# Moving the last down products and gates of passes 0 to 2 into the next pass, on one bank

## The chip, the cores and the metric

The kernel runs on one core of a Trainium2 chip, in one launch. The metric is the device time of one execution in microseconds. A core has a matrix engine (TensorE, PE in the profile; PEld is its weight load), a vector engine (VectorE, DVE), ScalarE (ACT), GpSimd (POOL), and SyncE (SP), which here issues DMAs. Each engine works through its own instructions in order; semaphores tie the engines together. PE writes its results into eight PSUM banks.

## The reference

A batch of 4 goes through three layers. What is computed for each batch:

```python
h = tok(x)                      # patches, rfft and a linear map, 64 channels
h = concatenate([h, txt])       # 1056 tokens of 64 channels
h = h + attn(layernorm(h))      # attention 1: full, relative bias, one head
h = h + ffn(layernorm(h))       # attention 2: causal, 4 heads of 16; then experts

# inside ffn, after attention 2 (x = x + y @ wo.T):
flat = rmsnorm(x, ln2_w)
probs = softmax(flat @ router_w.T); tp, ti = top_k(probs, 2)
weights = one_hot(ti) * tp / sum(tp)
for e in range(8):
    hh = silu(flat @ w1[e].T) * (flat @ w3[e].T)     # 170 hidden
    out = out + weights[:, e:e+1] * (hh @ w2[e].T)   # "down" and "gate"
return x + out
```

## The kernel before

**Tiles.** The 1056 tokens are nine tiles: eight of 128 and one of 32. The 8 x 170 hidden rows of the experts are 11 chunks (`NC`). The "up" step `("up", t, c)` computes chunk c of both up matrices for three tiles of tokens at once (t = 0, 1, 2); ACT takes the silu, DVE the product into `hid`. The down products of a tile are 11 matmuls (`down_piece`, one for each chunk) that accumulate all experts' outputs in one bank, 512 columns. When the eleventh is done, DVE's `gate_tile` multiplies the bank by the gates into `gated` (L1434), sums over experts into `gsum` (L1437), and adds `base`, the residual, into `res` (L1440). SP sends `res` to memory when six tiles of the batch are done, and the rest when nine are.

**The order.** All engines follow one list of steps, `ORDER`, in which the steps of neighbouring batches are mixed by hand. Two helpers build it. `place(main, (steps, places), ...)` puts each step of a side list before the step of the main list that its place names; `spread` mixes two lists evenly. A pass b consists of these stages: the second attention of batch b, mixed with the first attention of batch b + 1 (`A12`, whose late part is only the first attention; steps `S1`, `T1`, `E1`, `V1`, `O1` for scores, maxima's turn, exponentials' scores, product with V, output, and `S2` to `O2` for the second); the *middle* (`A12[LAST_A2:]`, 47 steps), into which `Y_MID` is placed (attention output split, transposes `turn4`, product `wo`, mean square `rmsa`, scaling `rmsb`, `turn5`, `router`) and the token products of batch b + 2 (`TOK_X`); and the *experts* (`MOE`, 33 up steps, then `MOE_END`, 11 groups of three down products), into which the end of the first attention's block (`X_END`), the heads of the next second attention (`HEADS`), and the preparation of batch b + 2 (`TOK_HEAD`, `TOK_TAIL`, with the steps `split1` and `stack1`) are placed. The last pass has only the second attention, `Y_MID` and the experts.

**Down products.** Those of tiles 0 to 5 run within the up steps of t = 1 and 2. Those of tiles 6 to 8 are `MOE_END`, behind the last up step. Two banks serve them: tile i has bank 4 + i % 2, so bank 4 and bank 5 alternate. Before a tile's first product PE waits until the gate of the tile before the last is done:

```python
w, dst, r = tokens(i), bank[4 + i % 2], rows_of(c)
if c == 0:
    if i >= 2:
        pe.wait_ge(s_res, NT * b + i - 1)
```

Bank 4 is otherwise that of the second attention's output (`V2`, `X2`), and bank 5 that of the first's (`V1`).

**Other engines.** In `rmsa` POOL computes the gain product, the root, and `base` for all nine tiles in one instruction (L1116), after a wait until the outputs of the pass before have left. `stack1` is six groups of transposes on PE, each copied out of one of two banks by ACT; `split1` is ACT casts and two DVE differences (L1256, L1257) ahead of it.

Of the kernel before, what the change touches and what calls it, by code (L numbers as in the profile page):

```python
# [22 lines left out]
ALU = mybir.AluOpType  # L23
# [9 lines left out]
P = 128  # L33
# [32 lines left out]
def pair(n):  # L66


    return n % 3 if n < NC else n % 2
# [136 lines left out]
START_AT = [5, 7, 8, 10, 12, 13, 15, 16, 16, 16, 16, 16, 16]  # L206
A12_END = A12[:LAST_A2] + place(A12[LAST_A2:], (Y_MID, MID_AT))
A12_TOK = A12[:LAST_A2] + place(A12[LAST_A2:], (Y_MID, MID_AT), (TOK_X, TOK_AT))

# [4 lines left out]
def of_pass(b, steps):  # L214


    return [[(e[0], 0 if e[0] in SETUP else b + SHIFT.get(e[0], 0)) + e[1:] for e in s] for s in steps]


ORDER = of_pass(-2, [[("fold", 0)]] + TOK_X + place(TOK_HEAD + TOK_TAIL, (WEIGHTS, WEIGHTS_AT)))  # L220
ORDER += of_pass(-1, A1 + place(X_END + HEADS, (TOK_X + TOK_HEAD + TOK_TAIL, START_AT)))
for _b in range(B - 2):
    ORDER += of_pass(_b, A12_TOK + place(MOE + MOE_END, (X_END + HEADS, X_AT), (TOK_HEAD + TOK_TAIL, NEXT_AT)))
ORDER += of_pass(B - 2, A12_END + place(MOE + MOE_END, (X_END + HEADS, X_AT)))
ORDER += of_pass(B - 1, A2 + Y_MID + MOE + MOE_END)


class Plan:
# [5 lines left out]
    def __init__(self, order):  # L234
# [7 lines left out]
        for at, s in enumerate(order):  # L242
# [20 lines left out]
            if kind == "up":  # L263
                nu += 1
                for k in range(2):
                    up_in[2 * pair(i * NC + s[3]) + k] = nu
            if kind == "down" and (i + 1) % NC == 0:
                down_in[4 + (2 * CHUNK_TILES + i // NC) % 2] = NT * b + 2 * CHUNK_TILES + i // NC + 1
            if kind in self.JOBS:
# [13 lines left out]
def program(nc, A, out):  # L283
    ctx = ExitStack()
    with ctx:
# [23 lines left out]
        scale = sb("scale", [P, 1])  # L309
        dft = sb("dft", [2 * NFREQ, PATCH])  # L310
        w_tok = sb("w_tok", [P, HALF, 2, C])
# [25 lines left out]

        h1, xl, x1, base, res = (sb(n, [P, NT, C]) for n in ("h1", "xl", "x1", "base", "res"))
        stat_y = sb("stat_y", [P, 8, NT])
# [27 lines left out]
        w_raw = hidf[0:2 * NFREQ, 0:C * C].rearrange("p (o c) -> p o c", o=C)  # L367
        nat = hidf[:, C * C:C * C + NWT * P].rearrange("p (k c) -> p k c", k=NWT)
        ptf = pt[:, :, :].rearrange("p a b -> p (a b)")
        c2 = ptf[0:C, 0:ROWS]  # L370
# [63 lines left out]

        plan = Plan(ORDER)

        def taken(eng, name, b, k):
# [4 lines left out]
        with nc.Block() as block:  # L442
# [52 lines left out]
            def _(pe):  # L495
# [249 lines left out]
                def up(b, t, c):  # L745


                    n, (a, z), r = t * NC + c, chunk_cols(t), rows_of(c)
                    if n == 0:
                        pe.wait_ge(s_red, plan.scores["up", b])  # L750
                        pe.wait_ge(s_exp, plan.exps["up", b])
                    if n == 2:
                        pe.wait_ge(s_ao2, NT * (b + 1))
                        pe.wait_ge(s_ao1, NT * min(b + 2, B))
                    last_use = max((m for m in range(n) if pair(m) == pair(n)), default=None)
                    if last_use is not None:
                        pe.wait_ge(s_u, 3 * NC * b + last_use + 1)
                    for k, first in ((0, W_ONE), (1, W_THREE)):
                        dst = bank[2 * pair(n) + k][0:r, 0:z - a]
                        nc.tensor.matmul(dst, wt(wt_hi, first + c, r), ht_m[:, a:z], start=True, stop=False)  # L760
                        last = nc.tensor.matmul(dst, wt(wt_lo, first + c, r), ht_m[:, a:z], start=False, stop=True)  # L761
                    last.then_inc(s_ab, 1)
                    if t >= 1:
                        for m in range(3 * c, 3 * c + 3):
                            down_piece(b, t - 1, m)

                def down_piece(b, t, m):


                    i, (c, e0, ne, blk) = CHUNK_TILES * t + m // NC, W2B[m % NC]  # L770
                    w, dst, r = tokens(i), bank[4 + i % 2], rows_of(c)
                    if m == 0:
                        pe.wait_ge(s_u, 3 * NC * b + (t + 1) * NC)
                    if c == 0:
                        if i >= 2:
                            pe.wait_ge(s_res, NT * b + i - 1)
# [219 lines left out]
            def _(pool):  # L996
# [110 lines left out]
                def rmsa(b, _):  # L1107
# [4 lines left out]
                    rstd(stat_y, 3, 1, 6).then_inc(s_rstd_y, 1)  # L1112
                    if b >= 1:
                        pool.wait_ge(s_out, 48 * b)

                    nc.gpsimd.tensor_tensor(base[:, :, :], h1[:, :, :], x1[:, :, :], ALU.add).then_inc(s_base, 1)  # L1116

# [10 lines left out]
            def _(dve):  # L1128
# [301 lines left out]
                def gate_tile(b, i):  # L1430
# [3 lines left out]
                    link(nc.vector.tensor_tensor(gated[0:w, :].rearrange("p (e c) -> p e c", c=C),  # L1434
                                                 bank[4 + i % 2][0:w, :].rearrange("p (e c) -> p e c", c=C),
                                                 per_token(gate_w[0:w, i, :], C), ALU.mult))
                    link(nc.vector.tensor_reduce(gsum[0:w, :], gated[0:w, :].rearrange("p (e c) -> p c e", c=C), AX.X, ALU.add))  # L1437
                    if i == 0:
                        dve.wait_ge(s_base, b + 1)
                    nc.vector.tensor_tensor(res[0:w, i, :], gsum[0:w, :], base[0:w, i, :], ALU.add).then_inc(s_res, 1)  # L1440

# [99 lines left out]
```

## Time and profile before

| what | value |
|---|---|
| time, median of 3 runs | 880.62 us (879.77 to 883.86) |
| the profiled execution: its time | 880.39 us |
| its span | 878.5 us, mean granted clock 0.877 |
| PE busy | 697.3 us (79%) |
| DVE busy | 521.6 us (59%) |
| ACT busy | 345.5 us (39%) |
| POOL busy | 138.2 us (16%) |
| down products, line 778 | 792 instructions, 105.1 us |

The span is what the profiler saw between the first and the last instruction; 1.9 us of the execution lie around it. Busy time is a sum over stages that differ, so it says which engine has most to do, and not which one a given stage waits for. The stages of the passes 0 and 1 repeat each other 194.4 us apart. The granted clock is the share of TensorE's full clock, 2.4 GHz; the lower level is 0.5, 1.2 GHz.

### The profile page before, as it was taken

The numbers are of one execution on the slowest core, as the hardware profiler recorded it, in microseconds if no ns is written. First come the engines' busy times: TensorE is split into PE (matmuls) and PEld (weight loads), VectorE is DVE, ScalarE is ACT, GpSimd is POOL, SyncE is SP. The second block draws the span as 40 slices with busy tenths as digits, with TensorE's granted clock in tenths as the row PEclk, the third lists the DMA queues.
The fourth block names the chain that finished last, engine by engine and source line by source line (L and its number), as shares of the span: only waits on it lengthen the run. The fifth ranks groups of instructions, "written<-read, shape, count | busy, mean of one in ns | idle before, by whom it ended". The sixth has DMA issues, their size and how long they took to land.

```text
span 878.5 us, 17661 instructions
## 1 busy us (share of the span) xinstructions
PE 697.3 (79%) x7005; PEld 505.5 (58%) x7021; DVE 521.6 (59%) x1244; ACT 345.5 (39%) x797; POOL 138.2 (16%) x250
## 2 busy tenths in 40 slices
PE   6648986388899878878999787787998788875597
PEld 6326763235676656635776566645776476453276
DVE  0453435565635498775544598766545898653566
ACT  0223223335533335435533435345543351454331
POOL 5130014200102042000102132000112230001100
PEclk9956976559999889969998889969999899798799
DMA  9820004100000500000000000000000000000000
GB/s 171 148 42 1 1 1 74 24 2 1 2 1 1 98 1 1 10 4 3 1 1 1 2 1 1 13 2 1 1 3 1 1 1 13 1 2 1 1 1 13
DMA packets 23849, 14.36 MB, mean 16 GB/s; under 512 B 14426, under 2 KB 23642, under 8 KB 23770
## 3 DMA queue, kind: packets, MB, share of 16 engines
q1 hardware_dynamic: 16426, 10.86, 6.8%
q10 hardware_dynamic: 7344, 2.39, 1.8%
q8 instruction: 57, 0.93, 0.4%
q14 instruction: 22, 0.18, 0.1%
HBM read 12.16 MB, written 1.09 MB: 15 GB/s over the span
## 4 chain that ended last, share of the span: by engine, by line
PE 53%; DVE 20%; ACT 14%; issue 6%; ACTq 4%; POOL 2%; POOLq 0%; DVEq 0%
PE bank L670 7%; ACT pt L935 7%; PE bank L778 7%; PE bank L723 5%; PE bank L684 4%; PE bank L705 4%; DVE hid L1447 4%; PE bank L541 3%; PE bank L652 3%; PE bank L760 3%; PE bank L761 2%; ACTq L837 2%; PE bank L658 2%; PE bank L653 2%; DVE gsum L1437 2%
## 5 line engine op out<-in xcount | busy, mean ns | idle before, releaser
L1287 DVE TENSOR_REDUCE pmax<-bank 128x1 f32<-128x512 f32 (+14 forms) x288 | 152.8, 538 | 111.9 <-PE bank L687 58.9
L935 ACT ACTIVATE pt<-bank 128x512 f32<-128x512 f32 (+4 forms) x328 | 141.3, 462 | 104.8 <-PE bank L658 30.0
L760 PE MATMUL bank<-ht_m,wt_hi 128*128 128x384 bf16 (+3 forms) x264 | 88.5, 342 | 32.9 <-DVE hid L1447 32.2
L778 PE MATMUL bank<-w2s,hid 128*128 128x128 f32 (+4 forms) x792 | 105.1, 277 | 0.4 <-DVE hid L1447 0.4
L778 PEld LDWEIGHTS bank<-w2s,hid 128*128 128x128 f32 (+2 forms) x792 | 100.6, 189 | 5.5 <-DVE hid L1447 0.9
L968 ACT ACTIVATE silu<-bank 128x384 f32<-128x384 f32 (+2 forms) x132 | 59.6, 464 | 100.0 <-PE bank L761 98.3
L670 PE MATMUL bank<-v,pt 128*128 128x65 f32 (+3 forms) x648 | 90.0, 284 | 5.8 <-ACT pt L935 5.8
L684 PE MATMUL bank<-fk,fq 128*32 128x352 bf16 (+6 forms) x232 | 86.8, 378 | 9.0 <-DVE pmax L1287 7.9
L670 PEld LDWEIGHTS bank<-v,pt 128*128 128x128 f32 (+3 forms) x648 | 79.7, 189 | 15.3 <-issue 5.0
L705 PE MATMUL bank<-fqm,fk 128*128 128x128 bf16 (+1 forms) x720 | 69.8, 214 | 22.9 <-ACT pt L935 20.8
L761 PE MATMUL bank<-ht_m,wt_lo 128*128 128x384 bf16 (+3 forms) x264 | 87.1, 337 | 0.0
L1447 DVE TENSOR_TENSOR hid<-bank,silu 128x384 f32<-128x384 f32 (+2 forms) x132 | 66.0, 519 | 32.1 <-ACT silu L968 31.3
L705 PEld LDWEIGHTS bank<-fqm,fk 128*128 128x128 bf16 x720 | 45.1, 100 | 58.9 <-issue 47.8
L652 PE MATMUL bank<-qt,kt 128*128 128x128 bf16 (+1 forms) x324 | 61.1, 220 | 5.9 <-ACT pt L935 4.1
L1296 DVE CUSTOM_DVE_ANT_0 bank<-bank,relq 128x384 f32<-128x384 f32 (+6 forms) x60 | 33.4, 556 | 54.1 <-PE bank L629 54.0
L760 PEld LDWEIGHTS bank<-ht_m,wt_hi 128*128 128x128 bf16 (+1 forms) x264 | 28.9, 110 | 57.1 <-DVE hid L1447 44.8
L653 PE MATMUL bank<-qm,kt 128*128 128x128 bf16 (+1 forms) x324 | 60.8, 219 | 0.0
L1046 POOL TENSOR_SCALAR fqb<-rmax 128x4 bf16<-128x4 f32 (+1 forms) x36 | 8.7, 241 | 307.8 <-DVE rmax L1316 307.8
L723 PE MATMUL bank<-pt,vf 128*32 128x128 f32 (+2 forms) x1440 | 46.6, 265 | 8.7 <-ACT pt L935 8.7
L652 PEld LDWEIGHTS bank<-qt,kt 128*128 128x128 bf16 x324 | 32.0, 99 | 22.4 <-issue 11.8
L723 PEld LDWEIGHTS bank<-pt,vf 128*32 128x32 f32 (+1 forms) x1440 | 33.6, 113 | 16.0 <-issue 13.6
L684 PEld LDWEIGHTS bank<-fk,fq 128*128 128x128 bf16 (+1 forms) x240 | 25.1, 105 | 28.0 <-DVE pmax L1287 20.5
(223 smaller groups left out, 1244.6 us busy)
## 6 DMA issues: line engine op xcount, KB each, us to landing
xs<-in_x SPq DMA_DIRECT2D x8, 1024.0 KB, 11.6
hid<-in_w ACTq DMA_DIRECT2D x4, 320.0 KB
out_dram<-res SPq DMA_DIRECT2D x4, 192.0 KB, 2.3
pt<-bias_ext SPq DMA_DIRECT2D x1, 576.0 KB, 7.6
pt<-in_w ACTq DMA_DIRECT2D x1, 340.0 KB, 12.7
hid<-in_tok_w SPq DMA_DIRECT2D x1, 288.0 KB
out_dram<-res SPq DMA_DIRECT2D x4, 64.0 KB, 1.7
const<-in_const ACTq DMA_DIRECT2D x1, 212.5 KB, 2.9
```

The lines of the kernel that those rows point to most:

```text
L652: nc.tensor.matmul(o, kt1[:, P * j:P * j + kw], qt[:, q0:q0 + w], start=True, stop=False)
L653: last = nc.tensor.matmul(o, kt2[:, P * j:P * j + kw], qm[:, q0:q0 + w], start=False, stop=(j > i))
L670: last = nc.tensor.matmul(bank[5][0:w, 0:C + 1], pt[0:kw, g % PT_RING, w * jj:w * jj + w], v1[0:kw, j, :], start=(j == 0), stop=(j == NT - 1))
L684: last = nc.tensor.matmul(dst[0:w, 0:k1 - k0], fq[:, h // 2, q0:q0 + w], fk[:, h % 2, k0:k1], start=True, stop=not diag)
L705: last = nc.tensor.matmul(o, fk[:, h % 2, P * j:P * j + kw], fqm[:, h // 2, q0:q0 + w], start=True, stop=(j < i))
L723: last = nc.tensor.matmul(bank[4][32 * h:32 * h + 32, 0:w], vf[0:kw, j, h % 2, :], pt[0:kw, g % PT_RING, w * jj:w * jj + w], start=(j == 0 ...
L760: nc.tensor.matmul(dst, wt(wt_hi, first + c, r), ht_m[:, a:z], start=True, stop=False)
L761: last = nc.tensor.matmul(dst, wt(wt_lo, first + c, r), ht_m[:, a:z], start=False, stop=True)
L778: last = nc.tensor.matmul(dst[0:w, C * e0:C * (e0 + ne)], hid[0:r, t % 2, c, q0:q0 + w], w2s[0:r, C * blk:C * (blk + ne)], start=(c == 0), ...
L935: nc.scalar.activation(pt[0:kw, g % PT_RING, 0:m * w], bank[2 + g % 2][0:kw, 0:m * w], ACT.Exp, scale=scale_).then_inc(s_exp, 1)
L1287: nc.vector.tensor_reduce(parts[:, n:n + 1], bank[g % 2][0:w, 0:cols[1] - cols[0]], AX.X, ALU.max).then_inc(s_red, 1)
L1447: nc.vector.tensor_tensor(hid[0:r, t % 2, c, 0:z - a], bank[2 * pair(n) + 1][0:r, 0:z - a], silu[0:r, n % 3, 0:z - a], ALU.mult).then_inc( ...
```

## The change

`MOE_END` of the passes 0, 1 and 2 is taken from behind the experts and put a stage on. For passes 0 and 1 its 11 groups are placed in the middle of the next pass, at the places `DOWN_AT` among its 47 steps. For pass 2 five groups are spread over the second attention of pass 3, and six placed within its `Y_MID` at `LATE_Y`. The gates of tiles 6 to 8 go with them, and the output DMAs that belong to these steps. The late tiles of a pass all use one bank: 4 for passes 0 and 1, 5 for pass 2. Pass 3 keeps its order. As the late gates now read `base` while the next pass writes it, `base` gets three more tiles and alternates between two slots for tiles 6 to 8, and POOL adds it in two instructions; the wait for the outputs goes to DVE's first gate of a pass. `dft` moves into the space of `hid`.

```diff
+LATE_A2, LATE_Y = 5, [1, 2, 3, 3, 4, 4]
+LATE = range(B - 1)
+DOWN_AT = [5, 8, 11, 15, 19, 22, 26, 30, 33, 38, 42]
+
+def late_tile(b, i):
+    return i >= 2 * CHUNK_TILES and b in LATE
+
+def down_bank(b, i):
+    return 4 + i % 2 if not late_tile(b, i) else 5 if b == B - 2 else 4
+
+def middle(b, *sides):
+    tail = of_pass(b, A12[LAST_A2:])
+    late = ((of_pass(b - 1, MOE_END), DOWN_AT),) if b - 1 in LATE else ()
+    return of_pass(b, A12[:LAST_A2]) + place(tail, *((of_pass(b, s), at) for s, at in sides), *late)
+
+def expert(b, *sides):
+    return place(of_pass(b, MOE if b in LATE else MOE + MOE_END), *((of_pass(b, s), at) for s, at in sides))
...
-    ORDER += of_pass(_b, A12_TOK + place(MOE + MOE_END, (X_END + HEADS, X_AT), (TOK_HEAD + TOK_TAIL, NEXT_AT)))
-ORDER += of_pass(B - 2, A12_END + place(MOE + MOE_END, (X_END + HEADS, X_AT)))
-ORDER += of_pass(B - 1, A2 + Y_MID + MOE + MOE_END)
+    ORDER += middle(_b, (Y_MID, MID_AT), (TOK_X, TOK_AT)) + expert(_b, (X_END + HEADS, X_AT), (TOK_HEAD + TOK_TAIL, NEXT_AT))
+ORDER += middle(B - 2, (Y_MID, MID_AT)) + expert(B - 2, (X_END + HEADS, X_AT))
+ORDER += spread(of_pass(B - 1, A2), of_pass(B - 2, MOE_END[:LATE_A2])) + place(of_pass(B - 1, Y_MID), (of_pass(B - 2, MOE_END[LATE_A2:]), LATE_Y))
+ORDER += of_pass(B - 1, MOE + MOE_END)
...
@@ up, PE @@
                     if n == 2:
                         pe.wait_ge(s_ao2, NT * (b + 1))
                         pe.wait_ge(s_ao1, NT * min(b + 2, B))
+                        if b >= 1:
+                            pe.wait_ge(s_res, NT * b)
@@ down_piece, PE @@
-                    w, dst, r = tokens(i), bank[4 + i % 2], rows_of(c)
+                    w, dst, r = tokens(i), bank[down_bank(b, i)], rows_of(c)
                     if c == 0:
-                        if i >= 2:
+                        if late_tile(b, i):
+                            pe.wait_ge(s_res, NT * b + i)
+                            if down_bank(b, i) == 4:
+                                pe.wait_ge(s_ao2, NT * (b + 2))
+                            else:
+                                pe.wait_ge(s_ao1, NT * (b + 2))
+                        elif i >= 2:
                             pe.wait_ge(s_res, NT * b + i - 1)
@@ rmsa, POOL @@
-                    if b >= 1:
-                        pool.wait_ge(s_out, 48 * b)
-                    nc.gpsimd.tensor_tensor(base[:, :, :], h1[:, :, :], x1[:, :, :], ALU.add).then_inc(s_base, 1)
+                    for lo_, hi_ in ((0, 2 * CHUNK_TILES), (2 * CHUNK_TILES, NT)):
+                        to = base_tile(b, lo_)
+                        last = nc.gpsimd.tensor_tensor(base[:, to:to + hi_ - lo_, :], h1[:, lo_:hi_, :], x1[:, lo_:hi_, :], ALU.add)
+                    last.then_inc(s_base, 1)
@@ gate_tile, DVE @@
                     if i == 0:
                         dve.wait_ge(s_base, b + 1)
+                        if b >= 1:
+                            dve.wait_ge(s_out, 48 * b)
```

## Rows read from the trace of the kernel before

**Rows 1.** The page: span, and busy time of each engine.

```profile
span 878.5 us, 17661 instructions
...
PE 697.3 (79%) x7005; PEld 505.5 (58%) x7021; DVE 521.6 (59%) x1244; ACT 345.5 (39%) x797; POOL 138.2 (16%) x250
```

**Rows 2.** Stretches: bounds and length, busy time of each engine, granted clock, DMA.

```profile
359.00:372.10 13.10, 11.34 (x114) 10.09 (x113) 9.76 (x17) 7.38 (x15) 0.00 (x0) 1.00 0.08 16
372.10:385.00 12.90, 7.95 (x43) 2.81 (x43) 9.96 (x19) 2.12 (x5) 0.45 (x2) 0.61 0.03 6
453.20:476.50 23.30, 23.19 (x203) 16.57 (x202) 10.71 (x29) 7.81 (x16) 5.80 (x7) 1.00 0.01 1
476.50:482.00 5.50, 4.02 (x22) 3.34 (x22) 1.95 (x7) 1.97 (x5) 0.42 (x2) 0.58 0.00 0
482.00:493.40 11.40, 10.19 (x130) 8.39 (x129) 4.05 (x14) 2.57 (x8) 1.89 (x4) 0.80 0.01 2
648.70:678.00 29.30, 26.95 (x328) 22.38 (x327) 15.18 (x46) 11.19 (x26) 8.32 (x13) 0.95 0.01 2
...
739.30:804.90 65.60, 48.94 (x700) 29.58 (x699) 37.92 (x89) 30.04 (x75) 4.10 (x18) 0.90 0.01 3
804.90:820.80 15.90, 4.27 (x56) 3.41 (x56) 5.78 (x10) 4.22 (x7) 4.59 (x3) 0.51 0.00 0
```

**Rows 3.** Timeline of PE, middle of pass 1: start, length, idle before and its releaser.

```profile
477.74 0.69 PE L670 MATMUL bank<-v,pt 32*128 32x65 f32 x2 [1.15 <-ACT pt L935]
...
488.87 0.43 PE L670 MATMUL bank<-v,pt 32*128 32x65 f32 x2 [0.49 <-ACT pt L935]
```

**Rows 4.** Timeline of the end of pass 0: PE, DVE and ACT.

```profile
361.17 4.29 PE L778 MATMUL bank<-w2s,hid 128*128 128x64 f32 x36
...
364.47 0.75 DVE L1257 TENSOR_TENSOR kb<-qkv,ka 128x576 bf16<-128x576 f32 x1
...
365.80 0.69 ACT L902 COPY qm<-bank 64x640 bf16<-64x640 bf16 x1 [2.77 <-PE bank L583]
...
370.63 1.65 ACT L896 COPY kt<-bank 128x416 bf16<-128x416 bf16 x3 [2.16 <-PE bank L583]
```

**Rows 5.** Timeline of DVE: the last gate tile of pass 0.

```profile
372.34 0.68 DVE L1434 TENSOR_TENSOR gated<-bank,gate_w 32x512 f32<-32x512 f32 x1 [1.73 <-PE bank L778]
...
374.08 0.21 DVE L1440 TENSOR_TENSOR res<-gsum,base 32x64 f32<-32x64 f32 x1
374.22 6.60 DVE L1287 TENSOR_REDUCE pmax<-bank 32x1 f32<-32x352 f32 x12
```

**Rows 6.** Timeline of the end of pass 2: PE and DVE.

```profile
732.21 7.22 PE L778 MATMUL bank<-w2s,hid 128*128 128x64 f32 x66
...
733.02 1.77 DVE L1279 COPY fk<-bank 64x640 bf16<-64x640 bf16 x4
...
741.36 4.77 DVE L1287 TENSOR_REDUCE pmax<-bank 32x1 f32<-32x352 f32 x9
```

**Rows 7.** Timeline of pass 1's middle around the place of group 3.

```profile
465.55 0.20 DVE L1336 TENSOR_TENSOR x<-bank,xl 32x64 f32<-32x64 f32 x1
...
465.11 1.11 PE L670 MATMUL bank<-v,pt 128*128 128x65 f32 x8
```

**Rows 8.** Timeline of PE: a group of down products at either clock.

```profile
316.98 1.49 PE L778 MATMUL bank<-w2s,hid 128*128 128x64 f32 x6
...
354.03 0.78 PE L778 MATMUL bank<-w2s,hid 128*128 128x128 f32 x6
```

**Rows 9.** Timeline of the last pass: an attention wait, then the middle's chain.

```profile
796.85 0.86 PE L723 MATMUL bank<-pt,vf 128*32 128x128 f32 x24 [0.73 <-ACT pt L935]
...
811.58 0.75 DVE L1152 TENSOR_REDUCE stat_y<-sq 128x9 f32<-128x576 f32 x1 [0.81 <-ACT sq L881]
...
814.68 1.95 DVE L1387 TENSOR_TENSOR qkv_y<-qkv_y,stat_y 128x576 f32<-128x576 f32 x1 [1.93 <-POOL stat_y L1008]
...
812.82 1.82 POOL L1008 TENSOR_TENSOR stat_y<-stat_y,const 128x9 f32<-128x9 f32 x1 [0.51 <-DVE stat_y L1383]
```

More of the change, by code:

```diff
@@ L206 @@
 START_AT = [5, 7, 8, 10, 12, 13, 15, 16, 16, 16, 16, 16, 16]
-A12_END = A12[:LAST_A2] + place(A12[LAST_A2:], (Y_MID, MID_AT))
-A12_TOK = A12[:LAST_A2] + place(A12[LAST_A2:], (Y_MID, MID_AT), (TOK_X, TOK_AT))
 SETUP = {"fold", "wa", "wt", "w2blocks", "rel", "relq", "w2"}
@@ L266, in __init__ @@
                     up_in[2 * pair(i * NC + s[3]) + k] = nu
+            if kind == "up" and i == 2 and s[3] == NC - 1:
+                down_in[4], down_in[5] = NT * b + 2 * CHUNK_TILES - 1, NT * b + 2 * CHUNK_TILES
             if kind == "down" and (i + 1) % NC == 0:
-                down_in[4 + (2 * CHUNK_TILES + i // NC) % 2] = NT * b + 2 * CHUNK_TILES + i // NC + 1
+                tile = 2 * CHUNK_TILES + i // NC
+                down_in[down_bank(b, tile)] = NT * b + tile + 1
             if kind in self.JOBS:
@@ L309, in program @@
         scale = sb("scale", [P, 1])
-        dft = sb("dft", [2 * NFREQ, PATCH])
         w_tok = sb("w_tok", [P, HALF, 2, C])
@@ L335, in program @@
         xt, ao_x = qkv[:, :, 0:C], qkv[:, :, C:2 * C]
-        h1, xl, x1, base, res = (sb(n, [P, NT, C]) for n in ("h1", "xl", "x1", "base", "res"))
+        h1, xl, x1, res = (sb(n, [P, NT, C]) for n in ("h1", "xl", "x1", "res"))
+        base = sb("base", [P, NT + CHUNK_TILES, C])
         stat_y = sb("stat_y", [P, 8, NT])
@@ L368, in program @@
         nat = hidf[:, C * C:C * C + NWT * P].rearrange("p (k c) -> p k c", k=NWT)
+        dft = hidf[0:2 * NFREQ, C * C + NWT * P:C * C + NWT * P + PATCH]
         ptf = pt[:, :, :].rearrange("p a b -> p (a b)")
@@ L435, in program, with base_tile @@
         plan = Plan(ORDER)
+        def base_tile(b, i):
+            return i if i < 2 * CHUNK_TILES else i + CHUNK_TILES * (b % 2)
         def taken(eng, name, b, k):
@@ L1434, in gate_tile @@
                     link(nc.vector.tensor_tensor(gated[0:w, :].rearrange("p (e c) -> p e c", c=C),
-                                                 bank[4 + i % 2][0:w, :].rearrange("p (e c) -> p e c", c=C),
+                                                 bank[down_bank(b, i)][0:w, :].rearrange("p (e c) -> p e c", c=C),
                                                  per_token(gate_w[0:w, i, :], C), ALU.mult))
@@ L1439, in gate_tile @@
                         dve.wait_ge(s_base, b + 1)
-                    nc.vector.tensor_tensor(res[0:w, i, :], gsum[0:w, :], base[0:w, i, :], ALU.add).then_inc(s_res, 1)
+                        if b >= 1:
+                            dve.wait_ge(s_out, 48 * b)
+                    nc.vector.tensor_tensor(res[0:w, i, :], gsum[0:w, :], base[0:w, base_tile(b, i), :], ALU.add).then_inc(s_res, 1)
                 def up(b, t, c):
```

## The prediction

> **What bounds the kernel now.** I read the page first [rows 1]: the matrix engine (PE) is busy 79% of the span and the vector engine (DVE) 59%, so on average PE leads, with room left. An average says nothing of the two places that the change touches, so the next view was the table of stretches [rows 2]. There the reader is to see three kinds. The middle of pass 1, from the last tile of the second attention to the first expert product (453.2 to 493.4), is a PE stage: in its first 23.3 us PE idles 0.11 us. The stretch after the experts of pass 0 (359.0 to 372.1) holds 11.34 us of PE work in 13.1. The middle of the last pass (804.9 to 820.8) is the opposite: PE works 4.27 us of 15.9, and a chain over ScalarE (ACT), DVE and GpSimd (POOL) sets the length. Last, the timeline of each engine gave the waits inside these stretches [rows 3 to 9].
>
> **What is moved.** Each of the passes 0 to 2 has 33 down products (11 groups of three; a product is two instructions in the trace) and three gate tiles after its last up product. A burst of 36 instructions takes 4.29 us before the next work starts, at full clock [rows 4]: 4.29 / 18 = 0.24, and with the overlapped end taken off 0.23 us a product, 33 x 0.23 = 7.6 us of PE a pass. A gate tile is three DVE instructions from 372.34 to 374.29, 1.95 us [rows 5], so 5.9 us of DVE a pass. Both totals stay; what counts is their cover.
>
> **What the ends of passes 0 and 1 give back.** Not 7.6 us. The first eighteen products lie over the split of the next batch's queries and keys: DVE finishes it at 365.22 [rows 4], whatever PE does, and the transposes behind it can't start sooner. Without products PE just idles there, from 361.2. After it come six transposes with two banks between them, each waiting for an ACT copy. ACT's copies begin at 365.80, and pause from 368.47 to 370.63 (2.16 us of idle before the last three) because PE is in its second burst of products [rows 4]. That pause goes: the last transpose is done at about 369.5, the first scores follow, and their first maximum on DVE starts at about 370.0 where it started at 374.22 after the last gate tile [rows 5]. That is 4.2 us. The idle 4 us at 361 to 365 should bring PE's clock down to 1.2 GHz earlier than now (the stretch 359.0 to 372.1 has a granted clock of 1.00, the one behind it 0.61 [rows 2]), which makes the four dependent transposes dearer, some 0.5 us. I take 3.7 us; bounds 3 and 4.5. Pass 1 has the same order of steps as pass 0, and I take the same for it.
>
> **The end of pass 2** has no next batch to prepare. PE does its 66 instructions at one go, and the first maximum starts at 741.36; without them the scores wait only for the copies of the keys on DVE, which end at 734.79 [rows 6]. With 0.4 us for the first score: 741.36 - 735.2 = 6.2, of which I take 6.0 (5.5 to 6.4).
>
> **What the middles of passes 1 and 2 pay.** Four terms.
> (a) The products, +7.6 us, in a stage where PE has next to no gap.
> (b) Cover. PE's gaps in pass 1's middle are five, of 0.29 to 1.15 us; the two longest are 1.15 and 0.49 [rows 3]. Groups stand ahead of these two and of the one of 0.29: -1.9 us. In pass 2's middle PE is idle 29.3 - 26.95 = 2.35 us [rows 2]; I take -1.5 of it.
> (c) A new wait. Before, tiles alternate between banks 4 and 5, and a product waits for the tile before the last. Now all late tiles of a pass have one bank, so the first product of tile 7 waits for the gate of tile 6, and that of tile 8 for that of tile 7. Eleven products make a tile and groups are of three: the wait stands inside group 3 (products 9, 10, 11) and inside group 7 (21, 22, 23), right behind the product that the gate itself waits for. No other PE work is queued between. The gate is 1.95 us [rows 5], and I estimate 0.35 us until the last product has drained and the semaphores are seen, so 2.3 us. Is DVE free then? Group 3 comes after the two `wo` results; in pass 1 DVE has added them by 465.75, as PE gets to that place at 465.11 plus two products [rows 7]. It is free in time. Behind the waiting product are queued on PE the products of the second attention stage with V (`V1`) and the token products, and ACT and DVE wait for those in turn. Two such waits: +4.6 us. From below 3.9 (2 x 1.95); there is no lower bound of zero, as the gate can't start before the product. Above: it also lets the clock fall.
> (d) The clock. In pass 1's middle it holds 1.00 until the gap of 1.15 us and has 0.58 in the 5.5 us behind [rows 2, 3]. A wait of 2.3 us in group 3 is twice that gap, so I expect 1.2 GHz after it too. A group of products is 0.78 us at 2.4 GHz and 1.49 at 1.2 [rows 8], so some 5 us at the lower level cost about 2.5 us of such work. Against it, filling the 1.15 us gap keeps the clock up until group 7. Bounds -4.6 (all low time of rows 2 in this middle, 5.5 x 0.42 / 0.5 + 11.4 x 0.20 / 0.5 = 9.2 us, half of it saved) and +5; I take +1.0 in pass 1 and +1.0 in pass 2.
> Pass 1: 7.6 - 1.9 + 4.6 + 1.0 = +11.3, less the end of pass 0, 3.7: **+7.6**. Pass 2: 7.6 - 1.5 + 4.6 + 1.0 = +11.7, less 3.7: **+8.0**. The third gate tile (group 10) has the last `V1` products and two up products ahead of anything that needs DVE; the new wait for it stands before the third up product. Its cover is PE's own work, and it costs up to 0.5 us if that is short.
>
> The Trainium skill (TensorE: Matmul & The Clock Gate, Part 1) says that the slow clock is the resting state and that activity lifts it. Taken alone it speaks for the change in (d): filled gaps would hold 2.4 GHz in the middle, and (d) would be -4.6 and not +1.0 in pass 1. The rows of pass 1 agree that the fall follows a gap.
>
> **The last pass.** Its second attention (739.3 to 804.9) takes five groups, in bank 5. PE is idle 65.6 - 48.94 = 16.7 us there in gaps of 0.2 to 0.8 us, waits for exponentials [rows 2, 9]. Fifteen products are 3.4 us; about half fall where PE would be the late one: +1.8 (0 to 3.4). Group 3 again holds a bank wait, 2.3 us, from which ACT has two banks to live on: +2.0 (1 to 2.3), and a fall of the clock +0.4. In the middle behind it the other six groups run in PE's idle time, but its DVE chain gets longer. Now DVE starts the mean square at 811.58, POOL computes the root from 812.82 for 1.82 us, and DVE goes on at 814.68 [rows 9]. Tile 7's gate stands before the mean square: DVE ended the `wo` sum at 810.76, so it ends at about 812.8, +1.2. Then eleven products (2.5 us at full clock, about 4.8 at the half [rows 8]; PE has rested, I take 4) and tile 8's gate, 1.95, stand in DVE's queue ahead of the second scaling: 812.8 + 4.0 + 2.0 = 818.8 against 814.68, +4.1 (2.5 to 5.5), less 0.5 for a warmer start of the up products: +3.6. Sum: -6.0 + 1.8 + 2.0 + 0.4 + 3.6 = **+1.8**.
>
> **Edits at nothing.** `base` is added on POOL in two instructions in place of one, with slots by parity: POOL has next to nothing behind it; 0.3 us if uncovered. The wait for the outputs of the pass before moves from POOL to DVE's first gate; those transfers are issued a whole middle's end and eleven up steps earlier, so it is over. SyncE (SP) gets its two output steps in the next middle, in front of the text load of the next batch and around the load of x: their gates are computed by then, and both loads have tens of us until use. `dft` in another tile costs nothing; its load still comes first. The new waits for `s_ao1` and `s_ao2` are met before group 0.
>
> **Sum.** 7.6 + 8.0 + 1.8 = +17.4 us on the profiled execution of 880.39 us: 897.8. The median of the runs, 880.62, is 0.2 us off, so the same holds for it: 898.
>
> **Rivals.** (1) *Faster: the clock is held.* If the groups keep PE at 2.4 GHz through the middles, and a bank wait costs nothing beside it because others run ahead meanwhile: pass 1 7.6 - 1.9 - 4.6 - 3.7 = -2.6; pass 2, with 29.3 x 0.05 / 0.5 = 2.9 us low of which half comes back, 7.6 - 1.5 - 1.5 - 3.7 = +0.9; last pass -6.0 + 1.8 and a warm up stage -1.5: -5.7. Total -7.4, 873 us. It decides as soon as the six waits cost under about 0.5 us each; the 0.11 us of idle in 23.3 [rows 2] speaks against it: an engine with no idle of its own has nothing to catch up in. Chance 0.09. (2) *No change: only the bank waits are hidden.* 1.9 less for pass 1 than (c) and (d): 7.6 - 1.9 - 3.7 = +2.0, pass 2 +2.4, last pass -6.0 + 1.8 + 1.5 = -2.7: 882 us. This needs DVE to gate before PE asks, which the place of the wait forbids. Chance 0.11. (3) *Heavier: each bank wait costs the clock too*, +2.5 more at each of four places in the middles, and the last pass +3: 898 + 8 + 3 = 909 us and above. For it: the stretches that begin with or hold long gaps stand at 0.61, 0.58 and 0.51 [rows 2]. Chance 0.14. (4) *The forecast*, 888 to 905: 0.66.
>
> **How the numbers follow.** The range of 8 in 10 leaves out rival 1, a part of rival 2 and the far end of rival 3: 883 to 909. About 0.5% (4.4 us) is what a measurement of this kernel can tell from no change. Faster 0.09, same 0.11, slower 0.80.
>
> **What would show it.** Right: in the middles of passes 1 and 2 two PE idles of 2 us or more each, ended by DVE's `res` (the third gate instruction), a middle of 50 us or more where it was 40.2, first maxima 4 us sooner after the last up product, and a granted clock under 1 behind group 3. Wrong: those idles under 1 us, a middle that grows by less than 6 us, or the whole of 7.6 us given back at the ends.

## The result, and the profile after

| what | before | after |
|---|---|---|
| time, median | 880.62 us (5 runs, 879.68 to 883.86) | 902.94 us (5 runs, 900.22 to 907.83) |
| ratio after to before | | 1.0268, 95% interval 1.0249 to 1.0286 |
| profiled execution: time, span | 880.39 us, 878.5 us | 907.83 us, 906.0 us |
| PE idle before down products until DVE's `res`, in all | none | 12.7 us |

The change costs 22.3 us on the medians. The profiled execution of after is the slowest of its five, 4.9 us over the median, so its total has to be read with that in mind. The page of after first: the span with the busy times, and the group of the down products (L821 now). Its last columns are the idle time of PE just before it and what ended most of that.

```profile
span 906.0 us, 17687 instructions
...
PE 719.4 (79%) x7021; PEld 520.2 (57%) x7021; DVE 517.7 (57%) x1244; ACT 346.4 (38%) x797; POOL 139.5 (15%) x254
...
L821 PE MATMUL bank<-w2s,hid 128*128 128x128 f32 (+4 forms) x792 | 116.8, 289 | 13.1 <-DVE res L1485 12.7
```

The same group on the page of before:

```profile
L778 PE MATMUL bank<-w2s,hid 128*128 128x128 f32 (+4 forms) x792 | 105.1, 277 | 0.4 <-DVE hid L1447 0.4
```

DVE has as many instructions as in [rows 1], 1244, and PE's busy time has grown by 22 us although the edit gives it no new product: the same 792 instructions take 289 ns in the mean where they took 277, and 105.1 us have become 116.8. Part of PE's work is slower, and 12.7 us of new idle stand before the products. The view of the waits says how many times:

```profile
PE bank L821 <- DVE res L1485: 12.7, 6, 2.2
```

Six waits, two in each of three passes, the longest 2.2 us. In the timeline of PE they stand where a tile begins inside a group (start, length, instruction, and the idle time before it in brackets). These are the first four, of the middles of passes 1 and 2, and the one in the last pass's attention; the sixth, 2.11 us, stands in the last pass's middle, at 837.79:

```profile
470.30 0.69 PE L821 MATMUL bank<-w2s,hid 128*128 128x64 f32 x2 [2.10 <-DVE res L1485]
...
492.23 0.85 PE L821 MATMUL bank<-w2s,hid 128*32 128x64 f32 x4 [2.16 <-DVE res L1485]
...
671.66 0.69 PE L821 MATMUL bank<-w2s,hid 128*128 128x64 f32 x2 [2.10 <-DVE res L1485]
...
690.07 0.85 PE L821 MATMUL bank<-w2s,hid 128*32 128x64 f32 x4 [2.09 <-DVE res L1485]
...
810.50 0.43 PE L821 MATMUL bank<-w2s,hid 128*128 128x64 f32 x2 [2.09 <-DVE res L1485]
```

The table of stretches shows what follows such a wait. Columns as in [rows 2]; here the middle of pass 1 up to its first wait, the wait, and the stretches behind it; then the whole middle of pass 1 and that of pass 2.

```profile
453.70:468.20 14.50, 14.46 (x143) 11.31 (x141) 5.64 (x18) 5.19 (x11) 1.19 (x4) 1.00 0.01 1
468.20:470.30 2.10, 0.00 (x1) 0.01 (x1) 1.94 (x3) 0.00 (x0) 1.40 (x1) 0.98 0.00 0
470.30:480.00 9.70, 9.70 (x31) 6.03 (x31) 0.84 (x2) 1.16 (x2) 0.00 (x0) 0.65 0.00 0
480.00:490.00 10.00, 9.49 (x95) 8.38 (x94) 5.76 (x16) 3.39 (x7) 4.27 (x5) 1.00 0.01 2
490.00:505.90 15.90, 13.31 (x154) 10.88 (x154) 7.89 (x20) 2.60 (x8) 1.88 (x4) 0.79 0.01 2
453.70:505.90 52.20, 46.96 (x420) 36.60 (x419) 22.07 (x57) 12.34 (x28) 8.75 (x14) 0.87 0.00 1
658.50:703.80 45.30, 40.62 (x396) 35.09 (x394) 19.79 (x54) 11.06 (x26) 8.44 (x14) 0.81 0.01 1
```

The whole middle of pass 1 in the kernel before, for comparison; that of pass 2 is in [rows 2]:

```profile
453.20:493.40 40.20, 37.40 (x353) 28.30 (x353) 16.71 (x48) 12.35 (x28) 8.11 (x13) 0.89 0.01 1
```

PE stands still for 2.10 us, while DVE does the gate (1.94 us of busy time), and the 9.70 us behind it have PE fully busy at a granted clock of 0.65: mostly 1.2 GHz. One instruction group makes it plain. The second part of the token products, eight of the same shape, took 3.65 us before and 5.92 us now; the first line is of the kernel before, the second of after.

```profile
466.05 3.65 PE L541 MATMUL bank<-xs,w_tok 128*128 128x512 f32 x8
```

```profile
472.49 5.92 PE L576 MATMUL bank<-xs,w_tok 128*128 128x512 f32 x8
```

From the timelines I read the borders of the stages in every run: the last transposed output of the second attention, the first up product, the last one. Lengths in us, of the profiled executions ("end + attention" is from the last up product to the last transposed output of the next pass):

| stage | before | after | difference |
|---|---|---|---|
| end of pass 0 + attention | 94.1 | 91.8 | -2.3 |
| middle of pass 1 | 40.2 | 52.2 | +12.0 |
| end of pass 1 + attention | 95.2 | 91.9 | -3.3 |
| middle of pass 2 | 29.2 | 45.3 | +16.1 |
| end of pass 2 + attention | 74.8 | 73.9 | -0.9 |
| middle of the last pass | 15.8 | 19.4 | +3.6 |
| all else | 529.2 | 531.5 | +2.3 |

The last row holds the start and the middle of pass 0, which hold no moved product and are 2.1 us longer here, and the four expert stages, 0.2 us in all. I take these 2.3 us as the drift of single executions: up to the first expert product the profiled executions of two kernels that are alike there, this one and that of run 3 below, take 301.1 and 296.4 us. The stages that the change touches lose 25.2 us together, more than the 22.3 us of the medians. What the ends give back is seen in the first maximum on DVE, which in [rows 5] stood at 374.22, 15.1 us after the last up product:

```profile
361.81 0.78 PE L821 MATMUL bank<-w2s,hid 128*128 128x64 f32 x6
...
368.09 1.15 PE L618 MATMUL bank<-identb,ql 128*128 128x128 bf16 x9 [4.08 <-DVE kb L1300]
370.23 1.42 PE L618 MATMUL bank<-identb,ka 128*128 128x128 bf16 x9 [1.00 <-ACT qt L939]
```

```profile
373.44 0.94 DVE L1330 TENSOR_REDUCE pmax<-bank 32x1 f32<-32x352 f32 x2 [4.80 <-PE bank L719]
```

It is 11.6 us after the last up product (361.86) now, 3.5 us less. PE idles 4.08 us for the split, and the transposes go slower behind it. In the two stretches from there on the clock is 0.77 and 0.50, where [rows 2] had 1.00 and 0.61, and by the end of the attention of pass 1 only 2.3 us of the 3.5 are left:

```profile
361.90:372.90 11.00, 5.36 (x47) 3.92 (x45) 5.87 (x11) 6.91 (x14) 0.00 (x0) 0.77 0.08 18
372.90:385.00 12.10, 9.27 (x45) 2.98 (x44) 8.24 (x17) 3.07 (x7) 0.45 (x2) 0.50 0.01 1
```

### The profile page after: what moved, and what is told of

The parts are those of the page before. It is cut to its first block, busy times and chain, and to the rows that moved or that the text cites. A ratio compares the mean times of both kernels' runs of the same rounds, so it can differ in the third digit from the quotient of the medians.

```text
span 906.0 us, 17687 instructions
## 1 busy us (share of the span) xinstructions
PE 719.4 (79%) x7021; PEld 520.2 (57%) x7021; DVE 517.7 (57%) x1244; ACT 346.4 (38%) x797; POOL 139.5 (15%) x254
## 4 chain that ended last, share of the span: by engine, by line
PE 57%; DVE 22%; ACT 13%; issue 5%; POOL 1%; DMA 1%; ACTq 0%; SPq 0%; DVEq 0%; POOLq 0%
PE bank L705 9%; PE bank L821 7%; ACT pt L978 6%; PE bank L719 5%; PE bank L758 5%; PE bank L740 4%; DVE hid L1492 4%; PE bank L576 4%; PE bank L687 3%; DVE gsum L1480 3%; PE bank L693 2%; PE bank L797 2%; PE bank L688 2%; PE bank L663 2%; PE bank L798 2%
## 5 line engine op out<-in xcount | busy, mean ns | idle before, releaser
L978 ACT ACTIVATE pt<-bank 128x512 f32<-128x512 f32 (+4 forms) x328 | 141.7, 462 | 116.8 <-PE bank L693 39.2
L821 PE MATMUL bank<-w2s,hid 128*128 128x128 f32 (+4 forms) x792 | 116.8, 289 | 13.1 <-DVE res L1485 12.7
L821 PEld LDWEIGHTS bank<-w2s,hid 128*128 128x128 f32 (+2 forms) x792 | 107.4, 196 | 22.1 <-DVE res L1485 13.5
L719 PE MATMUL bank<-fk,fq 128*32 128x352 bf16 (+6 forms) x240 | 93.2, 393 | 6.3 <-DVE fk L1322 2.9
L705 PEld LDWEIGHTS bank<-v,pt 128*128 128x128 f32 (+3 forms) x648 | 81.7, 193 | 12.3 <-issue 5.0
L740 PEld LDWEIGHTS bank<-fqm,fk 128*128 128x128 bf16 x720 | 46.2, 101 | 56.2 <-issue 44.5
L687 PE MATMUL bank<-qt,kt 128*128 128x128 bf16 (+1 forms) x324 | 63.4, 227 | 5.2 <-ACT pt L978 4.1
L688 PE MATMUL bank<-qm,kt 128*128 128x128 bf16 (+1 forms) x324 | 63.2, 226 | 0.0
## 6 DMA issues: line engine op xcount, KB each, us to landing
xs<-in_x SPq DMA_DIRECT2D x8, 1024.0 KB, 11.5
```

Of the source, the lines that this page charges most:

```text
L687: nc.tensor.matmul(o, kt1[:, P * j:P * j + kw], qt[:, q0:q0 + w], start=True, stop=False)
L688: last = nc.tensor.matmul(o, kt2[:, P * j:P * j + kw], qm[:, q0:q0 + w], start=False, stop=(j > i))
L705: last = nc.tensor.matmul(bank[5][0:w, 0:C + 1], pt[0:kw, g % PT_RING, w * jj:w * jj + w], v1[0:kw, j, :], start=(j == 0), stop=(j == NT - 1))
L719: last = nc.tensor.matmul(dst[0:w, 0:k1 - k0], fq[:, h // 2, q0:q0 + w], fk[:, h % 2, k0:k1], start=True, stop=not diag)
L740: last = nc.tensor.matmul(o, fk[:, h % 2, P * j:P * j + kw], fqm[:, h // 2, q0:q0 + w], start=True, stop=(j < i))
L821: last = nc.tensor.matmul(dst[0:w, C * e0:C * (e0 + ne)], hid[0:r, t % 2, c, q0:q0 + w], w2s[0:r, C * blk:C * (blk + ne)], start=(c == 0), ...
```

## The experiments

**1. The waits taken out of the middles.** Products, gates and bank are as changed, but the groups end at the borders of tiles: of each tile products 0-2, 3-5, 6-8 and 9-10. That makes twelve groups for eleven, and the last four places are new too.

```diff
-DOWN_AT = [5, 8, 11, 15, 19, 22, 26, 30, 33, 38, 42]
+DOWN_AT = [5, 8, 11, 15, 19, 22, 26, 30, 36, 38, 41, 43]
+LATE_SPLIT = [[("down", m) for m in r] for k in range(3) for r in (range(NC * k, NC * k + 3), range(NC * k + 3, NC * k + 6), range(NC * k + 6, NC * k + 9), range(NC * k + 9, NC * k + 11))]
...
-    late = ((of_pass(b - 1, MOE_END), DOWN_AT),) if b - 1 in LATE else ()
+    late = ((of_pass(b - 1, LATE_SPLIT), DOWN_AT),) if b - 1 in LATE else ()
```

> The changed kernel, but in the middles of passes 1 and 2 the groups of down products end at the borders of tiles (twelve groups for eleven), and the first group of a tile comes some steps after the last of the tile before, so that no product waits for a gate right behind it. Products, gates and bank are as changed. Theory (the waits on the one bank, and the lower clock behind them, carry most of the loss): four idles of 2.1 us go, 8.4 us, and with them some 4 to 5 us of work at the lower clock; 902.9 - 13 = 890 us (887 to 894), and the middle of pass 1 is about 46 us long instead of 52. Rival (the loss is the products' own time in a full stage, and the waits are made good elsewhere): 900 us or more.

Measured: 882.71 us, ratio to before 1.0035 (1.0022 to 1.0048). That is 20.2 us less than the change, more than I had expected (887 to 894). The two middles, pass 1's and pass 2's:

```profile
448.60:491.50 42.90, 42.22 (x418) 33.90 (x419) 21.45 (x56) 12.36 (x28) 8.76 (x14) 0.96 0.01 1
644.80:678.00 33.20, 33.01 (x395) 28.99 (x393) 19.91 (x53) 11.29 (x26) 8.96 (x14) 1.00 0.01 2
```

They are 42.9 and 33.2 us long where the change has 52.2 and 45.3: two waits in a middle cost 9.3 and 12.1 us, of which 4.2 each are the idle time itself. The rest is PE's own work taking longer: PE is busy 42.22 and 33.01 us here, 46.96 and 40.62 in the change, for the same products, at a granted clock of 0.96 and 1.00 against 0.87 and 0.81. The new places of the last groups are part of this run too; what a wait costs by itself is priced in runs 4 and 5. And 33 products, 7.6 us of PE at full clock, lengthen the middles by only 2.7 and 4.0 us once nobody waits: they fill the gaps and hold the clock, which in pass 1's middle was 0.89 on the whole before.

**2 and 3. The parts alone.** In one only pass 2's products are moved, in the other only those of passes 0 and 1. In the second the last pass therefore holds no late group.

```diff
-LATE = range(B - 1)
+LATE = [B - 2]
```

```diff
-LATE = range(B - 1)
+LATE = range(B - 2)
```

> The changed kernel with only pass 2's late products moved, passes 0 and 1 as in the kernel before. Theory: end of pass 2 with the second attention about -1 us, middle of the last pass +3.6 us, so 880.6 + 2.7 = 883.3 us (881 to 886). Rival (the last pass has so much idle time that this part pays, and the other two hide it): under 878 us.

Measured: 882.7 us, ratio 1.0025 (1.0008 to 1.0043).

> The changed kernel with only the late products of passes 0 and 1 moved, pass 2 as in the kernel before. Theory: these carry nearly all of the loss, 902.9 - 2.7 = 900 us (897 to 903). Rival (the parts depend on each other, as through the clock): 893 us or less, or no less than the changed kernel.

Measured: 900.5 us, ratio 1.0238 (1.022 to 1.0256). Together the two cost (882.7 - 880.2) + (900.5 - 880.2) = 22.8 us, the change 22.3: the parts add, and nine tenths come from the products of passes 0 and 1, whose new place is the middles of passes 1 and 2. Both rivals fall, that one part pays and that the parts hang together.

**4. Four waits alone, in the kernel before.** Nothing is moved. At the places of groups 3 and 7 in both middles stands a "hold". The cut is shortened, and its comments say which engine a function belongs to.

```diff
+def hold(b, k):   # PE
...
+    nc.tensor.matmul(bank[4][:, 0:P], hid[:, 0, 0, 0:P], w2s[:, 0:P], start=True, stop=True,
+                     skip_group_check=True).then_inc(s_hold, 1)
+    pe.wait_ge(s_held, 2 * (b - 1) + k + 1)
...
+def hold(b, k):   # DVE: a gate tile on bank 4, its result unused
+    dve.wait_ge(s_hold, 2 * (b - 1) + k + 1)
+    link(nc.vector.tensor_tensor(gated[...], bank[4][...], per_token(gate_w[:, k, :], C), ALU.mult))
+    link(nc.vector.tensor_reduce(gsum[...], gated[...], AX.X, ALU.add))
+    nc.vector.tensor_tensor(held[:, :], gsum[:, :], h1[:, k, :], ALU.add).then_inc(s_held, 1)
```

> The kernel before with nothing moved, and four waits added to price them alone: at the places of groups 3 and 7 in the middles of passes 1 and 2, PE does one product into bank 4, DVE does the three instructions of a gate tile on it, and PE waits for them. The result is unchanged, the work added is four products and four gates. Theory: each costs its 2.1 us of idle, about 8.5 us, plus what the clock takes behind them, 2 to 5 us: 880.6 + 12 = 893 us (889 to 896). Rival (PE's wait is made good, since the other engines work ahead meanwhile): under 885 us.

Measured: 896.02 us, ratio 1.0185 (1.0163 to 1.0207): four waits cost 15.8 us, nearly 4 us each, with no product moved. That is at the upper end of what I had expected (889 to 896), and the rival, under 885, falls. The middles:

```profile
452.10:497.90 45.80, 38.60 (x357) 29.05 (x356) 20.49 (x54) 12.33 (x28) 8.08 (x13) 0.88 0.01 1
653.20:692.70 39.50, 33.85 (x332) 28.36 (x330) 18.24 (x51) 11.05 (x26) 8.29 (x13) 0.77 0.00 1
```

They are 45.8 and 39.5 us, 5.6 and 10.3 more than before. Why so uneven? The stretches behind the first wait of pass 1's middle and behind that of pass 2's:

```profile
466.60:477.00 10.40, 10.29 (x74) 7.05 (x75) 4.04 (x11) 2.61 (x5) 2.47 (x2) 1.00 0.01 2
...
664.30:674.00 9.70, 9.48 (x57) 8.25 (x58) 4.02 (x10) 1.12 (x3) 3.19 (x2) 0.50 0.01 2
```

The idle before each was 2.13 us. Behind one the clock stayed at 1.00, behind the other it was 0.50. So a wait of this length may or may not cost the clock. And pass 1's middle loses it anyway at the old gap of 1.15 us, which this kernel still has, so there is less to lose.

**5. The same holds with PE busy.** Eight products into the idle bank while DVE works; DVE's first instruction then reads memory.

```diff
                     skip_group_check=True).then_inc(s_hold, 1)
+    for _ in range(8):
+        nc.tensor.matmul(bank[4][:, 0:P], hid[:, 0, 0, 0:P], w2s[:, 0:P], start=True, stop=True,
+                         skip_group_check=True)
```

> The kernel before with the four added waits of the run with waits alone, but PE does eight more products of the same kind into the idle bank while DVE does the gate (whose first instruction reads memory instead of the bank). PE is held as long as in the other run and is busy meanwhile, so the two differ in little but the clock behind the wait. Theory (about half of the price of a wait is the lower clock behind it): middle of pass 1 as before plus 4.4 us, of pass 2 plus 4.5 us (10.3 with the idle waits), 880.2 + 9 = 889 us (887 to 891). Rival (the price beyond 2.1 us is work that comes late on the other engines, so it does not matter whether PE is busy): 894 us or more, as with the idle waits.

Measured: 889.85 us, ratio 1.011 (1.0091 to 1.0129), so 6.2 us less than with the idle holds, within the range of the theory and under the rival's 894. The middle of pass 2 stands here, and then its stretch behind the first hold:

```profile
653.60:687.40 33.80, 31.37 (x365) 26.45 (x363) 19.01 (x51) 11.19 (x26) 8.64 (x13) 0.96 0.01 1
661.90:674.00 12.10, 11.25 (x107) 9.36 (x104) 8.75 (x19) 3.29 (x8) 5.55 (x6) 1.00 0.00 0
```

33.8 us where the idle holds gave 39.5: PE is held as long (2.66 us from the first product of the hold to the next work, 2.62 there), the clock stays at 1.00 behind it, and 5.7 us are gone. In pass 1's middle the busy hold changes 45.8 into 45.4 only, at the same mean clock of 0.88. In the run with idle holds the first of them had not cost the clock there; the fall came behind the old gap of 1.15 us, and the second hold stood in the low stretch already. So there was little clock to be saved. The theory of the clock holds for pass 2; of the 5.6 us that holds cost pass 1's middle, 1.4 stay beyond the idle time and this run doesn't take them away.

**6. Pass 2 grouped by tiles.** Only pass 2 moved, eleven products in the attention instead of fifteen, and no wait in it.

```diff
-LATE_A2, LATE_Y = 5, [1, 2, 3, 3, 4, 4]
-LATE = range(B - 1)
+LATE_A2, LATE_Y = 4, [1, 1, 2, 3, 4, 4, 4, 4]
+LATE = [B - 2]
...
-spread(of_pass(B - 1, A2), of_pass(B - 2, MOE_END[:LATE_A2]))
+spread(of_pass(B - 1, A2), of_pass(B - 2, LATE_SPLIT[:LATE_A2]))
```

> Only pass 2's products moved, as in the run with pass 2 alone (882.7 us), but grouped by tiles: the eleven products of tile 6 are spread over the last pass's attention in four groups, and tile 7's first product comes in the middle behind it. There is no wait for a gate inside the attention any more; 11 products instead of 15 are left in it. Theory (the bank wait and the clock behind it are the larger part of what the attention pays): end of pass 2 with the attention 75.5 - 2.1 - 2 - 0.9 = 70.5 us, the middle 19.5 to 20.5, total 878.5 us (876.5 to 880.5). Rival (single groups of products delay the attention by more than their own length, and the wait is hidden by its many small gaps): 881.5 us or more.

Measured: 877.45 us, ratio 0.999 (0.997 to 1.0009), a little under the middle of the theory's range; the rival, 881.5 or more, falls. From the kernel before it can't be told. The end of pass 2 with the attention, and the last middle:

```profile
727.60:799.80 72.20, 54.47 (x741) 34.58 (x743) 41.35 (x96) 31.25 (x77) 4.07 (x18) 0.86 0.02 4
799.80:816.90 17.10, 9.64 (x98) 8.58 (x97) 8.53 (x16) 4.22 (x7) 4.73 (x4) 0.80 0.02 4
```

72.2 and 17.1 against 75.5 and 19.5 in the first of the two runs with parts alone. I had put all of the gain into the attention (70.5, and 19.5 to 20.5 for the middle): it gained 3.3, not 5, and the middle 2.4 which I had not counted; there the clock is 0.80, and 0.50 in that run. The total was right by two errors that cancel.

**7, 8 and 9. A version that follows from this.** The idea is that what stays where PE waits anyway costs nothing: at the end of passes 0 and 1 the products of tiles 6 and 7 lie over the split, at the end of pass 2 those of tile 6 over the key copies. A gate behind them is taken out of the way of the first maxima and put after the first twelve scores. Only tile 8 (passes 0 and 1), or tiles 7 and 8 in two banks (pass 2), go a stage on, into gaps. A late tile waits again for the gate of the tile before the last. `LATE` is [2] in the first run, [0, 1] in the second and [0, 1, 2] in the third.

```diff
+FIRST_LATE = {0: 8, 1: 8, 2: 7}
+GATE_AT = 12
+KEEP = {0: MOE_END[:7] + downs((21, 22)), 1: MOE_END[:7] + downs((21, 22)), 2: MOE_END[:3] + downs((9, 11))}
+LATE_END = {0: downs((22, 25), (25, 28), (28, 31), (31, 33)), 1: downs((22, 25), (25, 28), (28, 31), (31, 33)),
+            2: downs((11, 15), (15, 17), (17, 21), (21, 22), (22, 25), (25, 28), (28, 31), (31, 33))}
+LATE_AT = {0: [24, 26, 38, 42], 1: [24, 26, 38, 42], 2: [1, 2, 3, 4, 5, 5, 5, 5]}
...
 def down_bank(b, i):
-    return 4 + i % 2 if not late_tile(b, i) else 5 if b == B - 2 else 4
+    return 4 + i % 2
```

> The kernel before but for pass 2: tile 6's products stay at the end of pass 2 (where PE waits for the copies of the keys anyway), its gate goes behind the first twelve scores of the last pass's attention, and tiles 7 and 8, in banks 5 and 4 in turn, have their products and gates in the idle times of the last pass's middle, each where DVE waits for another engine. Nothing is in the attention. Theory (what is moved costs by its cover at the place, and the attention had none to give): the end of pass 2 with the attention 69 us instead of 74.8, the middle 16.5 instead of 15.8, 880.2 - 5 = 875 us (873 to 878). Rival (the idle times of the attention and the middle belong to one chain that any added work delays): 881 us or more.

Measured (pass 2 alone): 870.56 us, ratio 0.9902 (0.9886 to 0.9918), better than expected (873 to 878). The attention is 69.0 us, as expected, and the middle 15.4, no longer than before although PE has 10.3 us of work in it, not 4.3:

```profile
797.10:812.50 15.40, 10.29 (x99) 9.09 (x99) 9.02 (x16) 4.23 (x7) 5.25 (x4) 0.73 0.00 0
```

These two stages give 6.2 us of the 9.1. The last pass's experts are 1.4 us shorter as well, 43.1 us for 44.5, but so they are in the next run (43.2), which changes nothing in that pass, so I don't count them as shown.

> The kernel before but for passes 0 and 1: the products of tiles 6 and 7 stay over the split that PE waits for anyway, tile 7's gate goes behind the first twelve scores of the next attention, and only tile 8 (eleven products and a gate, no second tile on its bank behind it) goes into the next middle, in front of its gaps. Theory: the ends give back the 4 us that the whole move gives back, the middles pay nothing or gain a little by the clock: 880.2 - 8 = 872 us (869 to 876). Rival (the first maxima are held by something else than the products and gates moved): 879 us or more.

Measured (passes 0 and 1): 868.54 us, ratio 0.9875 (0.9854 to 0.9895). Both ends with their attention are 90.4 us (94.1 and 95.2 before). The middle of pass 1 is 37.1 us, shorter than the 40.2 it had without the eleven products. Its granted clock is 1.00 throughout, 0.89 before. The middle of pass 2 gains nothing: 30.2 us, 29.2 before, at a clock of 0.96 where it was 0.95 [rows 2]. These four stages give 10.6 us of the 11.2. The time is just under the expected range (869 to 876).

```profile
449.50:486.60 37.10, 36.14 (x376) 27.31 (x375) 18.14 (x51) 12.35 (x28) 8.75 (x14) 1.00 0.01 2
```

> The two preceding edits together, for all three passes. Theory: they are in different stages and add: 880.2 - 5 - 8 = 867 us (863 to 872). Rival (they undo each other through the clock): no better than the better one of the two alone.

Measured (all three passes): 860.2 us, ratio 0.9785 (0.9764 to 0.9806), 2.2% faster than the kernel before. The median of the kernel before beside these runs is 879.7 us. The sum of the two parts would be 879.7 - 9.1 - 11.2 = 859.4, so they add but for 0.8 us, and the rivals of all three runs fall. This time too lies under the expected range (863 to 872), since each part gave more than forecast.

## Why the prediction was right, and where it was not

It forecast 898 us; 902.94 was measured, inside the range of 883 to 909 and on the side forecast. The bank waits, the step that it added to the plain count of the work, were right. What missed is the size of one term, the clock in pass 2's middle. In the stages that the change touches the forecast was +17.4 us and the profiled pair has +25.2; the medians differ by 22.3, and the rest of the kernel varies from one execution to the next, so a part of how near 898 came is luck. Step by step:

- **Ends of passes 0 and 1, -3.7 us.** The first maxima come 3.5 us sooner (11.6 and 11.5 us after the last up product, 15.1 before in both). Of the whole stretch with the attention -2.3 and -3.3 are left. I had charged the clock 0.5 us in the transposes; in pass 0 it was too little by about 1 us, as the low clock went on into the attention.
- **End of pass 2, -6.0 us.** The first maximum came 11.2 us after the last up product and comes 5.5 after it now (755.35 to 760.84): -5.7.
- **The middles, (a) to (d).** The stretches of both kernels split the growth in the prediction's own terms: (c) is the idle ended by `res`, (b) is what the rest of PE's idle time lost, and (d) is what PE's busy time grew by beyond the 7.6 us of the products at full clock.

| term | pass 1, forecast | measured | pass 2, forecast | measured |
|---|---|---|---|---|
| (a) products | +7.6 | (7.6) | +7.6 | (7.6) |
| (b) cover | -1.9 | -1.8 | -1.5 | -1.9 |
| (c) bank waits | +4.6 | +4.3 | +4.6 | +4.2 |
| (d) clock | +1.0 | +2.0 | +1.0 | +6.1 |
| middle | +11.3 | +12.0 | +11.7 | +16.1 |

- **The bank waits, (c).** Six idles of 2.09 to 2.16 us, ended by DVE's `res`. Place and count were right, the length nearly: no run shows the 0.35 us that I put on top of DVE's 1.95, the idles come out 0.15 to 0.2 us above it.
- **The clock, (d), +1.0 us a middle.** This is the term that was mis-sized. In pass 2 it is +6.1 us, beyond the +5 that I gave as its upper bound in pass 1. There the clock had been 0.95 [rows 2], so two waits had more to take than in pass 1, where it had been 0.89. And I had set the groups' holding of the clock against the waits: run 1 has the first alone, and there (d) is -2.8 in pass 1 and -1.5 in pass 2 (42.22 - 37.40 - 7.6 and 33.01 - 26.95 - 7.6). The Trainium skill (TensorE: Matmul & The Clock Gate, Part 1) says that the slow state is the default and that activity lifts it. Run 1 agrees: 0.96 in pass 1's middle where it was 0.89, and 1.00 in pass 2's where it was 0.95.
- **The last pass.** Attention with end: -6.0 + 4.2 = -1.8 forecast, -0.9 measured. Middle: +3.6 forecast, +3.6 measured, and this is luck in part. The order was as written: mean square at 837.65 behind tile 7's gate, tile 8's gate from 841.88, the scaling at 843.76. But counted from the start of the middle the scaling begins 14.6 us in, where it was 9.8, so 4.8 us later and not 4.1; and it takes 0.74 us where it took 1.95, which the prediction did not have (see the last section). From its end to the first up product it is 4.2 us in both kernels, so the 0.5 us that I took off for a warmer start does not show.
- **Rival 3** (a wait costs the clock too) is what pass 2 shows; it should have been part of the forecast. Its own sum is off: four times 2.5 is 10 and not 8, so it stands for 911 us. **Rival 1** had its mechanism right and its condition wrong: the groups do hold the clock, but the waits were not hidden. Run 1, which waits only in the last pass, still is no faster than before: its middles grow by 2.7, 4.0 and, in the last pass, 3.6 us, and the three ends with their attentions give back 7.3 us in all.

What stays open: why the idle of 2.13 us in pass 1's middle of the run with the idle holds left the clock at 1.00, and an equal one in pass 2's did not. No run here was made for that. Nor does one show what the last 1.4 us are that the holds cost pass 1's middle beyond their idle time.

## What to carry to other kernels

Before work is moved into another stage, ask two things of its old place as well: what does it hide there (here the first 18 products covered a wait of 4 us that stayed), and which piece of it holds up the next stage (here only the last 11 products and the last gate). Where moved work comes with one buffer instead of two, count the points at which its producer meets its consumer with nothing queued between; each costs the consumer's whole time, and in a stage at full clock it can cost as much again or more behind it (here 10.3 us for two waits with 4.2 us of idle). Grouping at the borders of the buffer took 20 us off the changed kernel.

## What the runs showed of the hardware

Not expected was how dear a short idle of TensorE is in a full stage: four idles of 2.1 us cost 15.8 us alone, and keeping PE busy with useless products in them made the kernel 6.2 us faster. Nor was this, in DVE's scaling of `hn_y` against POOL's sum for `base`. In [rows 9] the scaling takes 1.95 us, and POOL's sum runs beside it:

```profile
814.61 1.40 POOL L1116 TENSOR_TENSOR base<-h,x 128x576 f32<-128x576 f32 x1
```

After the change a late gate pushes the scaling of the last pass past POOL's sum, and the same instruction takes 0.74 us; first the line of DVE, then that of POOL.

```profile
843.76 0.74 DVE L1430 TENSOR_TENSOR qkv_y<-qkv_y,stat_y 128x576 f32<-128x576 f32 x1
```

```profile
840.68 1.54 POOL L1158 TENSOR_TENSOR base<-h,x 128x384 f32<-128x384 f32 x2
```

The other passes of the same execution bear it out. In pass 2's middle the scaling also comes after POOL's sum and takes 0.75 us. In passes 0 and 1 nothing delays it, and the two still meet; here pass 0, DVE and then POOL:

```profile
281.89 1.54 DVE L1430 TENSOR_TENSOR qkv_y<-qkv_y,stat_y 128x576 f32<-128x576 f32 x1 [0.87 <-POOL stat_y L1051]
```

```profile
281.83 2.05 POOL L1158 TENSOR_TENSOR base<-h,x 128x384 f32<-128x384 f32 x2
```

POOL's sum, two instructions now, takes 2.05 us beside the scaling and 1.54 without it, so both engines lose. How much DVE loses follows POOL's instruction that began just before: in the kernel before that one ends at 816.01 and the scaling at 816.63, 0.62 us later; here the first of POOL's two ends at 282.82 and the scaling at 283.43, 0.61 us later. It looks as if the scaling could do nearly nothing until POOL's instruction was over. No run was made for this; the numbers come from where the two happened to meet.
